# Low-rank projection columns at 32-aligned places, and the weight splits of the start-up dealt anew to GpSimd and VectorE

### Which function is being tuned?

```python
x = x + xattn(layernorm(x), ctx)          # x @ W_in, plus a decaying scan over ctx rows
x = layernorm(x)
q1, k1, v = x @ Wq, x @ Wk, x @ Wv
q2 = x @ Wqa @ Wqb                        # Wqa 512x64
k2 = softmax(x @ Wka @ Wkb)               # Wka 512x64
gk1 = log_sigmoid(x @ Wg1a @ Wg1b + bg1) / 16     # Wg1a 512x16
gk2 = log_sigmoid(x @ Wg2a @ Wg2b + bg2) / 16     # Wg2a 512x16
e = softmax(x @ We)                       # We 512x4, the best of 4 is taken
g = x @ Wga @ Wgb                         # Wga 512x64
o = gla(q1, k1, v, gk1) + gla(q2 * e, k2 * e, v, gk2 of the chosen copy)
out = x + (rmsnorm(o) * norm_w * silu(g)) @ Wo
```

### Which lines change?

The low-rank columns are laid out in 256 columns and We behind them: the second gate's 16 columns move from column 208 to 224, the 16-column gaps behind both gates are multiplied too, and the 12 matmuls of a tile are 260 wide instead of 228. In the start-up, GpSimd no longer makes the lower half of w_up_hi and w_up_lo (eight operations) but makes wv_lo; VectorE no longer makes wv_lo but w_up_lo and the choice by lo_rows, whose six small operations move from its beginning to its end.

```diff
--- before.py
+++ after.py
@@ -32,7 +32,6 @@
 NE = 4
 SLOTS = 1 + NE
 LORA, GLR = 64, 16
-LOW = 3 * LORA + 2 * GLR
 LN_EPS = 1e-5
 RMS_EPS = 1e-5
 NORMALIZER = 16.0
@@ -87,7 +86,7 @@
         wq_lo, wk_lo, wv_lo, w_in_lo = (sb(n, [P, KC, D], F32R) for n in ("wq_lo", "wk_lo", "wv_lo", "w_in_lo"))
         wo_hi, wo_lo = (sb(n, [P, KC, D], F32R) for n in ("wo_hi", "wo_lo"))
 
-        low_hi, low_lo = (sb(n, [P, KC, LOW + NE], F32R) for n in ("low_hi", "low_lo"))
+        low_hi, low_lo = (sb(n, [P, KC, 2 * P + NE], F32R) for n in ("low_hi", "low_lo"))
         we_s = sb("we_s", [P, KC, NE])
         w_up_hi, w_up_lo = (sb(n, [P, 2, D], F32R) for n in ("w_up_hi", "w_up_lo"))
         g_res_s = sb("g_res_s", [P, KC])
@@ -425,22 +424,6 @@
             then(g.memset(keep[:, 0:NT].rearrange("p (b t) -> p b t", t=TB)[:, :, 0:1], 0.0))
 
             pool.wait_ge(s["small_in"], 16 * SMALL)
-            pool.wait_ge(s["weights_rounded"], 1)
-            pool.wait_ge(s["prologue_step"], 5)
-            parts = 0
-
-            def part(ins):
-                nonlocal parts
-                parts += 1
-                ins.then_inc(s["weights_split"], 1)
-                pool.wait_ge(s["weights_split"], parts)
-
-            for z, w_z in enumerate((w_up_hi, w_up_lo)):
-                part(g.tensor_scalar(w_z_rows[64:P, z, :], w_z_rows[64:P, z, :], lo_rows[64:P, 0:1], 0.0, ALU.mult, ALU.add))
-                part(g.tensor_scalar(w_z[64:P, 1, :], w_z[64:P, 1, :].bitcast(F32), lo_rows[64:P, 1:2], 0.0, ALU.mult, ALU.add))
-                part(g.tensor_tensor(w_z[64:P, 1, :], w_z[64:P, 1, :].bitcast(F32), w_z_rows[64:P, z, :], ALU.add))
-            part(g.tensor_tensor(w_up_lo[0:LORA, 1, :], w_up_rows[0:LORA, 1, :], w_up_hi[0:LORA, 1, :].bitcast(F32), ALU.subtract))
-            part(g.tensor_tensor(w_up_lo[:, 0, :], w_up_rows[:, 0, :], w_up_hi[:, 0, :].bitcast(F32), ALU.subtract))
             for k in range(KC):
                 pool.wait_ge(s["wo_in"], 16 * 2 * KC)
                 g.tensor_scalar(wo_rows[k], wo_rows[k], norm_col[:, 0:1], 0.0, ALU.mult, ALU.add).then_inc(s["wo_scaled"], 1)
@@ -450,7 +433,7 @@
             pool.wait_ge(s["wo_split"], KC)
             g.memset(state[:, :, :, :], 0.0)
             g.memset(depool_last[:, :], 0.0).then_inc(s["zeroed"], 1)
-            for n, (stage, hi, lo) in enumerate(zip(w_stage, (wq_hi, wk_hi), (wq_lo, wk_lo))):
+            for n, (stage, hi, lo) in enumerate(zip(w_stage, (wq_hi, wk_hi, wv_hi), (wq_lo, wk_lo, wv_lo))):
                 for k in range(KC):
                     pool.wait_ge(s["weights_rounded"], n * KC + k + 2)
                     g.tensor_tensor(lo[:, k, :], stage[k][:, :], hi[:, k, :].bitcast(F32), ALU.subtract).then_inc(s["weights_split"], 1)
@@ -536,7 +519,7 @@
 
             act.wait_ge(s["consts_made"], 1)
             for c0, w, src in ((0, LORA, wqa), (LORA, LORA, wka), (P, LORA, wga), (P + 64, GLR, wg1a),
-                               (P + 64 + GLR, GLR, wg2a)):
+                               (P + 96, GLR, wg2a)):
                 sc.dma_start(w_low[:, :, c0:c0 + w], src.rearrange("(c p) n -> p c n", p=P)).then_inc(s["small_in"], 16)
             for r0, h, src in ((0, 0, wqb), (64, 0, wkb)):
                 sc.dma_start(w_up_rows[r0:r0 + src.shape[0], h, :], src).then_inc(s["small_in"], 16)
@@ -570,10 +553,10 @@
                     sc.copy(hi[:, k, :], stage[k][:, :]).then_inc(s["weights_rounded"], 1)
 
             act.wait_ge(s["centred"], 3 * KC + 1)
-            sc.copy(low_hi[:, :, 0:LOW], w_low[:, :, 0:LOW])
-            sc.copy(low_hi[:, :, LOW:LOW + NE], we_s[:, :, :]).then_inc(s["weights_rounded"], 1)
+            sc.copy(low_hi[:, :, 0:2 * P], w_low)
+            sc.copy(low_hi[:, :, 2 * P:2 * P + NE], we_s[:, :, :]).then_inc(s["weights_rounded"], 1)
             act.wait_ge(s["split_made"], 1)
-            act.wait_ge(s["weights_split"], 2 * KC + 8)
+            act.wait_ge(s["weights_split"], 3 * KC)
 
             def step(i, u):
                 a, b, c = i, i - 1, i - 2
@@ -752,7 +735,7 @@
                 last = mm(bank[3][:, 2 * P:2 * P + NE], mean_of, we_s[:, k, :], start=(k == 0), stop=(k == KC - 1))
             last.then_inc(s["means_made"], 1)
             pe.wait_ge(s["split_made"], 1)
-            pe.wait_ge(s["weights_split"], 2 * KC + 8)
+            pe.wait_ge(s["weights_split"], 3 * KC)
 
             def rows(j):
 
@@ -832,7 +815,7 @@
 
                     at(pe, s["xn_lo_made"], b)
                     for k in range(KC):
-                        last = times(bank[1][:, 0:LOW + NE], xn_hi, xn_lo, low_hi, low_lo, k)
+                        last = times(bank[1][:, 0:2 * P + NE], xn_hi, xn_lo, low_hi, low_lo, k)
                     last.then_inc(s["low_made"], 1)
                 if live(c):
                     at(pe, s["q1_t_made"], c)
@@ -1000,12 +983,6 @@
                 dve.wait_ge(s["prologue_step"], n)
 
             dve.wait_ge(s["consts_made"], 1)
-            ve.tensor_scalar(lo_rows[:, 0:1], row_no[:, :], 81.0, None, ALU.is_ge)
-            then(ve.tensor_scalar(lo_rows[:, 1:2], row_no[:, :], 97.0, None, ALU.is_lt))
-            then(ve.tensor_tensor(lo_rows[:, 0:1], lo_rows[:, 0:1], lo_rows[:, 1:2], ALU.mult))
-            then(ve.tensor_scalar(lo_rows[:, 1:2], row_no[:, :], 114.0, None, ALU.is_equal))
-            then(ve.tensor_tensor(lo_rows[:, 0:1], lo_rows[:, 0:1], lo_rows[:, 1:2], ALU.add))
-            then(ve.tensor_scalar(lo_rows[:, 1:2], lo_rows[:, 0:1], -2.0, 1.0, ALU.mult, ALU.add))
             dve.wait_ge(s["lens_in"], 16 * (B + 1))
             ve.tensor_copy(lens_f, lens_i32).then_inc(s["lens_float"], 1)
             dve.wait_ge(s["lens_turned"], 1)
@@ -1079,17 +1056,26 @@
             ve.tensor_tensor(we_s[:, :, :], we_s[:, :, :],
                              bank[3][:, 2 * P:2 * P + NE].unsqueeze(1).to_broadcast([P, KC, NE]),
                              ALU.subtract).then_inc(s["centred"], 1)
-            for k in range(KC):
-                dve.wait_ge(s["weights_rounded"], 2 * KC + k + 2)
-                ve.tensor_tensor(wv_lo[:, k, :], w_stage[2][k][:, :], wv_hi[:, k, :].bitcast(F32), ALU.subtract)
+            ve.tensor_tensor(w_up_lo[:, 0, :], w_up_rows[:, 0, :], w_up_hi[:, 0, :].bitcast(F32), ALU.subtract)
+            ve.tensor_tensor(w_up_lo[0:LORA, 1, :], w_up_rows[0:LORA, 1, :], w_up_hi[0:LORA, 1, :].bitcast(F32), ALU.subtract)
+            ve.tensor_scalar(lo_rows[:, 0:1], row_no[:, :], 81.0, None, ALU.is_ge)
+            then(ve.tensor_scalar(lo_rows[:, 1:2], row_no[:, :], 97.0, None, ALU.is_lt))
+            then(ve.tensor_tensor(lo_rows[:, 0:1], lo_rows[:, 0:1], lo_rows[:, 1:2], ALU.mult))
+            then(ve.tensor_scalar(lo_rows[:, 1:2], row_no[:, :], 114.0, None, ALU.is_equal))
+            then(ve.tensor_tensor(lo_rows[:, 0:1], lo_rows[:, 0:1], lo_rows[:, 1:2], ALU.add))
+            then(ve.tensor_scalar(lo_rows[:, 1:2], lo_rows[:, 0:1], -2.0, 1.0, ALU.mult, ALU.add))
+            for z, w_z in enumerate((w_up_hi, w_up_lo)):
+                then(ve.tensor_scalar(w_z_rows[64:P, z, :], w_z_rows[64:P, z, :], lo_rows[64:P, 0:1], None, ALU.mult))
+                then(ve.scalar_tensor_tensor(w_z[64:P, 1, :], w_z[64:P, 1, :].bitcast(F32), lo_rows[64:P, 1:2],
+                                             w_z_rows[64:P, z, :], ALU.mult, ALU.add))
             dve.wait_ge(s["weights_rounded"], 3 * KC + 2)
-            ve.tensor_tensor(low_lo[:, :, 0:LOW], w_low[:, :, 0:LOW], low_hi[:, :, 0:LOW].bitcast(F32), ALU.subtract)
-            then(ve.tensor_tensor(low_lo[:, :, LOW:LOW + NE], we_s[:, :, :],
-                                  low_hi[:, :, LOW:LOW + NE].bitcast(F32), ALU.subtract))
+            ve.tensor_tensor(low_lo[:, :, 0:2 * P], w_low, low_hi[:, :, 0:2 * P].bitcast(F32), ALU.subtract)
+            then(ve.tensor_tensor(low_lo[:, :, 2 * P:2 * P + NE], we_s[:, :, :],
+                                  low_hi[:, :, 2 * P:2 * P + NE].bitcast(F32), ALU.subtract))
 
             dve.wait_ge(s["small_in"], 16 * SMALL)
             ve.tensor_scalar(g_init_s[:, :], g_init_s[:, :], B_COEF, None, ALU.mult).then_inc(s["split_made"], 1)
-            dve.wait_ge(s["weights_split"], 2 * KC + 8)
+            dve.wait_ge(s["weights_split"], 3 * KC)
             dve.wait_ge(s["zeroed"], 1)
 
             def step(i, u):
@@ -1111,10 +1097,10 @@
                     ve.tensor_scalar(low_tok[:, 0:192], bank[1][:, 0:192], rs2[:, pb:pb + 1], None, ALU.mult)
                     for z in range(2):
                         last = ve.tensor_scalar(low_tok[:, 192 + P * z:240 + P * z].rearrange("p (n r) -> p n r", r=GLR),
-                                                bank[1][:, 192 + GLR * z:192 + GLR * (z + 1)].unsqueeze(1).to_broadcast([P, 3, GLR]),
+                                                bank[1][:, 192 + 32 * z:208 + 32 * z].unsqueeze(1).to_broadcast([P, 3, GLR]),
                                                 rs2[:, pb:pb + 1], None, ALU.mult)
```

(2 more changed lines are left out.)

### What does the profiler show before the change?

How to read it: one execution, slowest core, us unless ns; L and a number is a source line. 1 busy time by engine, 2 the same in 40 slices (tenths; PEclk the granted TensorE clock), 3 DMA queues, 4 the chain that set the end, 5 groups by cost and what they waited for, 6 DMA issues and landing times.

```text
span 2251.2 us, 49196 instructions
## 1 busy us (share of the span) xinstructions
PE 2182.5 (97%) x15855; PEld 1649.3 (73%) x15855; DVE 1984.7 (88%) x4438; ACT 1364.3 (61%) x2719; POOL 1091.9 (49%) x892
## 2 busy tenths in 40 slices
PE   4599999999999999999999999999999999999997
PEld 2377777777777777777777777777777777777775
DVE  6788988988988898898898898898898898898896
ACT  1565665655665666665666666666666566565563
POOL 6445444544544544544554454454544544554452
PEclk9799999999999999999999999999999999999999
DMA  4233233223323323323323323323323323323320
GB/s 128 44 42 48 26 44 47 27 44 47 27 43 47 28 43 47 28 42 47 33 37 47 34 36 46 40 32 46 47 25 45 47 26 44 47 26 44 47 13 16
DMA packets 51186, 91.52 MB, mean 41 GB/s; under 512 B 15252, under 2 KB 15348, under 8 KB 51160
## 3 DMA queue, kind: packets, MB, share of 16 engines
q1 hardware_dynamic: 46112, 89.60, 31.8%
q10 hardware_dynamic: 5048, 1.59, 0.3%
HBM read 57.22 MB, written 16.78 MB: 33 GB/s over the span
## 4 chain that ended last, share of the span: by engine, by line
PE 96%; DVE 2%; issue 0%; ACTq 0%; ACT 0%; POOL 0%; DMA 0%; DVEq 0%; POOLq 0%
PE pair_r L769 12%; PE pair_r L771 11%; PE pair_r L770 11%; PE pair_a L784 6%; PE pair_a L921 5%; PE pair_o L763 4%; PE pair_o L979 3%; PE pair_r L807 3%; PE pair_r L763 3%; PE pair_o L792 3%; PE pair_o L799 3%; PE pair_o L980 3%; PE pair_o L983 3%; PE pair_a L815 3%; PE pair_o L822 3%; PE pair_o L914 3%
## 5 line engine op out<-in xcount | busy, mean ns | idle before, releaser
L484 POOL TENSOR_TENSOR gate_lo<-gate_l,gate_hi 128x512 fp32r<-128x512 f32 x128 | 163.8, 1299 | 301.4 <-ACT gate_hi L632 301.4
L470 POOL TENSOR_TENSOR rs_a<-var_a,minus_half 128x2 f32<-128x2 f32 x64 | 45.1, 705 | 377.5 <-DVE var_a L1143 377.5
L590 ACT CAST xhat_hi<-pair_o 128x512 fp32r<-128x512 f32 x64 | 37.4, 585 | 227.1 <-PE pair_o L763 227.0
L674 ACT ACTIVATE v_e<-pair_r,onehot_rs 128x512 f32<-128x512 f32 x256 | 155.0, 690 | 14.2 <-PE pair_a L921 9.8
L516 POOL TENSOR_TENSOR state<-state,dec_first 128x1280 f32<-128x1280 f32 x64 | 149.4, 2334 | 12.7 <-DVE dec_first L1328 9.0
L492 POOL TENSOR_TENSOR kt<-k,e1m 128x512 f32<-128x512 f32 x64 | 83.9, 1312 | 136.3 <-ACT e1m L652 136.3
L614 ACT ACTIVATE gate_l<-gate_l 128x1024 f32<-128x1024 f32 x64 | 68.0, 1062 | 110.4 <-DVE gate_l L1177 110.4
L502 POOL TENSOR_TENSOR o_rs<-o_var,minus_half 128x8 f32<-128x8 f32 x64 | 128.8, 2012 | 6.7
L500 POOL TENSOR_TENSOR o<-o,g_silu 128x512 f32<-128x512 f32 x64 | 81.8, 1278 | 98.9 <-ACT q L666 98.9
L921 PE MATMUL pair_a<-v_e,kt 128*64 128x256 f32 x1024 | 126.4, 389 | 3.5 <-DVE o L1245 3.5
L921 PEld LDWEIGHTS pair_a<-v_e,kt 128*64 128x64 f32 x1024 | 68.5, 138 | 79.5 <-issue 48.5
(11 more groups left out here) (384 smaller groups left out, 7744.3 us busy)
## 6 DMA issues: line engine op xcount, KB each, us to landing
ctx<-in_ctx SPq DMA_DIRECT2D x64, 512.0 KB, 3.6
xs<-in_x SPq DMA_DIRECT2D x64, 256.0 KB, 3.7
depool_last<-depool SPq DMA_DIRECT2D x64, 256.0 KB, 11.2
out<-x_late SPq DMA_DIRECT2D x64, 256.0 KB, 2.2
k<-e1m SPq DMA_DIRECT2D x128, 2.0 KB, 1.7
ctx<-in_L_xattn_W_in SPq DMA_DIRECT2D x1, 1024.0 KB, 6.3
k<-gate_l SPq DMA_DIRECT2D x64, 2.0 KB, 1.7
q<-in_L_ffn_Wq SPq DMA_DIRECT2D x2, 256.0 KB, 7.5
```

Of the source, the lines that this page charges most:

```text
L484: g.tensor_tensor(gate_lo[:, z, :], gate_l[:, z, :], gate_hi[:, z, :].bitcast(F32), ALU.subtract).then_inc(s[lo], 1)
L674: last = sc.mul(v_e[:, e, :], bank[3][:, :], onehot_rs[:, e:e + 1])
```

### How long did it take before?

| | |
|---|---|
| median of 3 runs | 2256.45 us (2252.93 to 2256.46) |
| profiled execution | 2252.93 us, span 2251.2 us |
| TensorE matmuls | 2182.5 us, 97% of the span |
| VectorE | 1984.7 us, 88% |
| ScalarE | 1364.3 us, 61% |
| GpSimd | 1091.9 us, 49% |
| chain that ended last | TensorE 96%, VectorE 2% |
| TensorE's first matmul of the loop | at 74.07 us, after 15.5 us idle, released by VectorE's operation on g_init_s |
| mean granted TensorE clock | 0.991 |

### What was predicted before the run?

The prediction took the loop to be bound by TensorE alone, and VectorE's end to release TensorE in the start-up. It summed 2256.45 + 9 (loop) + 4 (start-up) = 2269.5 us, range 2261 to 2276 us.

### Did it help?

Slower: a run takes 0.58% more time than it did.

| | before | after |
|---|---|---|
| median | 2255.52 us (2252.93 to 2256.46) | 2268.08 us (2267.24 to 2268.49) |
| profiled execution, span | 2252.93 us, 2251.2 us | 2271.72 us, 2270.0 us |
| TensorE matmuls | 2182.5 us | 2197.9 us |
| first matmul of the loop | at 74.07 us | at 79.36 us |

The ratio of after to before is 1.0058, 95% interval 1.0044 to 1.0072: the change makes the kernel slower by some 13 us (9.9 to 16.2).

What follows compares the result with a forecast made beforehand.

Steps and rivals of the forecast that it cites:

- VectorE's tail: Start-up, VectorE's work whose end releases TensorE: predicted to end some 3 to 5 us later.
- 9 us in the loop: Loop: 12 matmuls in each of 64 tiles widen from 228 to 260 columns; counted between 5.2 and 10.5 us.
- 4 us in the start-up: Start-up: VectorE's tail 3 to 5 us later, the counting stage moved 1 to 2 us either way; counted as 4 us.
- 13.7 ns a matmul: Loop: 32 more columns at 0.43 ns each, from the line between 228 and 512 columns; 10.5 us over 64 tiles.
- the second price: Loop: if the 228-column spacing is partly a floor, 260 columns take 118.5 ns, 6.8 ns more a matmul, 5.2 us.
- The term that was too small: Start-up: beside GpSimd's subtractions for wv_lo, VectorE's operations slow down, as four subtractions had taken 1.5 us each instead of 0.68.
- the head of the start-up: Start-up: GpSimd's earlier start on wo may move the counting stage by 1 to 2 us either way.
- The way to no slowdown: Loop adds 2 us, GpSimd gives back 2 us in the counting stage: about 2258 us; chance within 0.2% 0.10, faster 0.03.

### Why was the prediction right: the sum held, the length of VectorE's tail was mis-sized?

The forecast was 2269.5 us, slower by 13 us, as the sum of 9 us in the loop and 4 us in the start-up. Measured were 2268.08 us against 2255.52 us, a ratio of 1.0058 (1.0044 to 1.0072).

**The main cause is the width of twelve matmuls in a loop that TensorE alone bounds.** With nothing changed but 260 instead of 228 columns the kernel took 1.0037 times as long (1.0025 to 1.0049), and the 61 steps between a once-a-tile matmul grew from 2045.81 to 2053.91 us. The forecast took for granted that every nanosecond of TensorE shows in the end, because TensorE's waits in the loop were 0.3 us in 2000. That was right: in the changed kernel it had none, and a step grew by 0.128 us, where twelve matmuls of 10.0 ns more give 0.12.

**The price of a column.** The forecast had two prices: 13.7 ns a matmul from the straight line between the spacings of 228 and 512 columns (111.7 and 233 ns), and 6.8 ns if the 228-column spacing were partly a floor, a time that it doesn't go below however few the columns. It counted 9 us between them, as a judgement and not a sum; 10.0 ns a matmul and 8 us were measured, between the two prices. With widths of 228, 260, 292 and 324 in one kernel the spacings were 111.5, 119.6, 133.7 and 150.0 ns, so the first 32 columns are cheap (8 to 10 ns) and the next ones cost 14 to 16 ns, or 12 to 15 when blocks at the same place of a tile are compared. That fits something that keeps the spacing up at 228, as the second price supposed, but it hides only about a quarter of the 13.3 ns that 32 columns make at one a cycle of 2.4 GHz (10.0 measured in the changed kernel), and what it is stays open. The Trainium skill, page "TensorE: Matmul & The Clock Gate", section "Back-to-back issue gap", states for a matmul by itself at the fast clock about N / 2.4 + 2.5 ns, from which an estimate is 97.5 ns at 228 columns and 110.8 at 260; for a stream of weight loads and matmuls, as here, it states that both set the spacing. The spacings in the trace, 111.7 and 121.7 ns, are both above the formula, and their difference of 10.0 ns is below its 13.3.

**The start-up came out as counted, but not step by step, and in part by luck.** With only the new order of the start-up the kernel took 1.0016 times as long (1.0008 to 1.0025), 3.6 us, where 4 us were counted. In the profile after, the first matmul of the loop came 5.3 us later (79.36 against 74.07 us), in the one with the new order alone 4.3 us later. The step that was mis-sized is VectorE's last stretch ahead of the loop: the forecast added 3 to 5 us to it; it grew by 6.1 us, from 4.0 to 10.1. The work in it was sized well (about 4.8 us new by the kernel in which GpSimd stood idle, where 5 were counted, less the four subtractions that left it, 2.4 us where 2.7 were counted). The term that was too small is the waiting for GpSimd: the forecast's 3 to 5 us leave at most 2.7 for it, and it was 3.5. The forecast priced GpSimd's company only for large subtractions. The chain shows that it also stretches a multiplication of one column per partition (0.99 us instead of 0.17) and a 64-row product with a per-partition factor (1.27 instead of 0.50). When the four subtractions that make wv_lo were given back to VectorE, so that GpSimd stood idle, the stretch took 9.0 us with 2.4 us more work in it: 3.5 us of the 10.1 were waiting. The Trainium skill, page "GPSIMD Engine Reference", section "Specifications", states that the two engines share their SBUF interfaces, with contention for VectorE's instructions that read two SBUF inputs or run in a 2-port mode. The trace agrees: subtractions with one operand in PSUM kept their 0.68 us beside GpSimd, while one with both in SBUF, issued while GpSimd's ran, went to 1.74.

**What gave part of it back** was the head of the start-up, for which the forecast allowed 1 to 2 us either way. VectorE's last stretch began at 69.21 us after, and at 68.36 us with the new order alone, against 69.98 and, with the width alone, 70.22 us. Two things lie in these numbers. One is the order: GpSimd's subtractions for wo_lo, the rest of the output weights, ended at 47.7 us after instead of 50.6, and VectorE's seven small additions, a chain of dependent operations, ran free of them and took 1.43 us instead of 4.03. Before:

```profile
47.41 4.03 DVE L1047 TENSOR_TENSOR kt<-kt 128x8 f32<-128x8 f32 x7
48.10 2.48 POOL L449 TENSOR_TENSOR wo_lo<-state,wo_hi 128x512 fp32r<-128x512 f32 x2
```

and after:

```profile
41.94 5.79 POOL L432 TENSOR_TENSOR wo_lo<-state,wo_hi 128x512 fp32r<-128x512 f32 x2
...
49.56 1.43 DVE L1024 TENSOR_TENSOR kt<-kt 128x8 f32<-128x8 f32 x7
```

The other goes with TensorE's clock and hides part of the first: the additions also began 2.2 us later after (49.56 against 47.41 us). They follow the counting stage, an exchange between TensorE and VectorE that counts where each tile's context rows begin, and between 32 and 46 us the mean granted clock was 1.00 in the profile before but 0.88 after. The profiles fall into two groups by it. At 1.00 the last stretch began at 69.98 us in the old order and at 67.77 and 67.12 us in two kernels with the new one; at 0.76 in the old order it began at 70.22, and at 0.88 in the new one at 69.21 and 68.36. So by these single profiles the new order gave back 1.0 to 2.9 us, of which the profiles before and after show 0.8 between them. That the order and the clock are the reasons was read from the traces and not tried by itself. That this gain about made up for the waiting that was counted too low is luck as far as the forecast goes: it had put the head at nothing on balance.

**The way to no slowdown** that was named, a spacing that 260 columns barely exceed, with 2 us given back in the counting stage, failed at its first half: 8 us in the loop, not 2.

### What carries over to other kernels?

In a loop where one engine never waits, read the distance between the starts of its operations, multiply by the count, and trust the sum: 32 unused columns in 12 matmuls of a step cost 0.13 us of 33.5 us in each of the three kernels profiled with 260 columns. Before a piece of work is moved from VectorE to GpSimd to shorten VectorE's stretch, look at what VectorE will run beside it: with two inputs in SBUF even an operation on one column waited until GpSimd's subtraction had ended, and moving 2.4 us of work away left the stretch 1.1 us longer than it was with that work in it.

### What did the runs show of the hardware?

- The spacing of matmuls with 128-column weights is not a straight line in the number of moving columns: 111.5, 119.6, 133.7, 150.0 ns at 228, 260, 292, 324 columns, and 233 ns at 512, all at a granted clock of 1.00. At an equal width of 228 columns the place in the tile moved it between 108.3 and 112.8 ns.
- VectorE and GpSimd took turns by whole operations when both read SBUF this way: a one-column multiplication of two inputs issued at 71.71 us ended at 72.69, as GpSimd's subtraction did (72.67); alone it takes 0.16 us. A one-column operation with a single input took 0.15 us beside GpSimd's next subtraction (at 72.73 us), so it did not wait.
- A pipeline's last steps, where TensorE has gaps, took from 87.2 to 93.8 us in six profiled executions, one of each kernel, with the granted clock falling from 1.00 in different stretches.
